# Routing and norm jobs at other units, expert loads after the last row pieces, four buffers for places and weights

**Trace summary.** How to read it: one execution, slowest core, us unless ns; L and a number is a source line. 1 busy time by engine, 2 the same in 40 slices (tenths; PEclk the granted TensorE clock), 3 DMA queues, 4 the chain that set the end, 5 groups by cost and what they waited for, 6 DMA issues and landing times. The chain is left out here.

```text
span 1665.2 us, 30755 instructions
## 1 busy us (share of the span) xinstructions
PE 1465.2 (88%) x9786; PEld 1009.9 (61%) x9787; DVE 938.7 (56%) x2169; ACT 800.1 (48%) x1625; POOL 668.8 (40%) x708
## 2 busy tenths in 40 slices
PE   3899999999969999779999999997729999999994
PEld 2555565555448888645565555553327787888873
DVE  2777767776537777467778877775322222222221
ACT  1366556566725555326556555554414443444431
POOL 3353545444213323345565666553322232323321
PEclk9799999999979999779999999998859999999997
DMA  7432333223024353333343343344562323233234
GB/s 139 150 99 87 99 98 97 77 90 100 26 73 148 131 166 133 121 115 107 109 127 112 114 132 121 107 128 161 199 253 33 51 48 48 45 51 49 47 51 121
DMA packets 175506, 173.29 MB, mean 104 GB/s; under 512 B 47776, under 2 KB 159776, under 8 KB 174240
## 3 DMA queue, kind: packets, MB, share of 16 engines
q1 hardware_dynamic: 151168, 133.09, 26.5%
q0 software_dynamic: 13296, 18.00, 6.1%
q10 hardware_dynamic: 10928, 20.73, 3.7%
HBM read 105.73 MB, written 70.20 MB: 106 GB/s over the span
## 5 line engine op out<-in xcount | busy, mean ns | idle before, releaser
L976 DVE TENSOR_REDUCE ffn_maxes<-ffn_row 128x1 f32<-128x384 f32 (+3 forms) x352 | 216.3, 635 | 99.3 <-PE ffn_row L500 98.0
L976 DVE TENSOR_REDUCE self_maxes<-self_row 128x1 f32<-128x384 f32 (+3 forms) x352 | 213.1, 637 | 96.2 <-PE self_row L500 93.4
L672 ACT ACTIVATE ffn_probs<-ffn_key 128x512 f32<-128x512 f32 (+1 forms) x352 | 187.3, 558 | 125.5 <-PE ffn_key L512 122.1
L1658 POOL DMA_INDIRECT result_rows<-y_sb,expert_meta x71 | 114.9, 1619 | 300.3 <-DVE y_sb L1755 263.5
L672 ACT ACTIVATE self_probs<-self_key 128x512 f32<-128x512 f32 (+1 forms) x352 | 186.2, 558 | 100.1 <-PE self_key L512 96.6
L497 PE MATMUL ffn_row<-k_rows,ffn_q_rows 96*128 96x384 bf16 (+3 forms) x512 | 134.5, 316 | 31.1 <-DMA k_rows<-ffn_parts 17.7
L497 PE MATMUL self_row<-k_rows,self_q_rows 96*128 96x384 bf16 (+3 forms) x512 | 133.0, 313 | 20.4 <-DVE self_maxes L976 12.0
L1075 POOL TENSOR_SCALAR_AFFINE_SELECT self_probs<-self_probs 128x512 f32<-128x512 f32 x128 | 80.5, 635 | 165.0 <-ACT self_probs L672 165.0
L1721 ACT ACTIVATE y_sb<-expert_ht 128x512 f32<-128x512 f32 x71 | 42.5, 598 | 207.5 <-PE expert_ht L1684 207.5
L1710 PE MATMUL expert_out<-x_sb,y_sb 128*128 x568 | 134.2, 379 | 0.8 <-ACT y_sb L1721 0.8
L512 PE MATMUL ffn_key<-ffn_q_rows,k_rows 98*128 98x256 bf16 (+3 forms) x512 | 130.4, 308 | 2.9 <-DMA ffn_q_rows<-ffn_max 1.6
(11 more groups left out here) (319 smaller groups left out, 3452.3 us busy)
## 6 DMA issues: line engine op xcount, KB each, us to landing
split_weights<-y_sb SPq DMA_DIRECT2D x64, 256.0 KB, 2.6
hidden_w<-split_weights ACTq DMA_DIRECT2D x8, 2048.0 KB, 15.5
self_q_rows<-self_parts SPq DMA_DIRECT2D x192, 64.0 KB, 2.3
k_rows<-self_parts SPq DMA_DIRECT2D x192, 64.0 KB, 2.3
ffn_q_rows<-ffn_parts SPq DMA_DIRECT2D x192, 64.0 KB, 2.3
k_rows<-ffn_parts SPq DMA_DIRECT2D x192, 64.0 KB, 2.3
y_sb<-sorted_rows SPq DMA_DIRECT2D x71, 128.0 KB, 2.1
y_sb<-in_L_ffn_w_dram SPq DMA_DIRECT2D x32, 256.0 KB, 3.3
```

Source lines behind the costliest of these rows:

```text
L672: act.activation(probs[g % 2][:, at:at + len(heads) * n], key_ps[(u + g) % 2][:, 0:len(heads) * n], ACT.Exp, scale=DK ** -0.5).then_inc(ex ...
L976: dve.tensor_reduce(maxes[g % 2][:, heads[0]:heads[-1] + 1, qt], row_ps[step % ROW_BANKS][:, 0:len(heads) * n].rearrange("p (h n) -> p h n ...
L1658: pool.indirect_dma_start(out=result_dram, out_offset=bass.IndirectOffsetOnAxis(ap=meta[k][:, 0:1].bitcast(U32), axis=0), in_=result[k], i ...
```

**Starting point.**

| what | us |
|---|---|
| median of 3 runs | 1664.54 (1663.66 to 1668.94) |
| the profiled execution, its own time | 1666.99 |
| its span in the profile | 1665.2 |
| PE busy | 1465.2 (88%) |
| PE weight loads busy | 1009.9 (61%) |
| DVE busy | 938.7 (56%) |
| ACT busy | 800.1 (48%) |
| POOL busy | 668.8 (40%) |

**Reference program.**

```python
x = x + self_attention(layernorm(x))               # 16 heads of 16, causal
x = x + cross_attention(layernorm(x), ctx_1024)     # one head
h = layernorm(x, ln1_scale, ln1_shift)              # the "ffn" layer
x = x + attention(h, wq, wk, wv, wo, bo)            # 16 heads of 16, causal
h = layernorm(x, ln2_scale, ln2_shift)
scores = h @ gate_w                                 # 8 experts
topk_scores, topk_idx = top_k(scores, 2); topk_probs = softmax(topk_scores)
out_e = (silu(h @ w1[e]) * (h @ w2[e])) @ w3[e]     # hidden width 512, for the two chosen experts
x = x + sum over the two of topk_probs * out_e
```

**Patch.** It does six things. The statistics of layer norm for a sequence, one job at (0, 6) of the body before it, become three jobs at (2, 3), (2, 6) and (2, 7) of the body before that one; the first sequence keeps one job at (0, 6). The routing jobs from the gate product to the scaled weights move to later units. The first two expert loads are issued at the end of group 2 of the last sequence, once all row pieces are in, and not at the end of group 1, once the parts are in DRAM. The pool makes the padding row at the start of group 1 of the last body (and not after the last scatter), and the row of indices at the start of the phase. In the expert stage, places and weights (`meta`) have four buffers, the load of a tile's `meta` waits for the scatter of the tile four before it and not two, and the loops of all engines take four tiles a turn.

```diff
@@ ATT_HOOKS
-    (0, 6): [("stats1", 1, None)],
+    (0, 6): [("stats0", 1, None)],
-    (2, 3): [("mt1", 0, 1)],
+    (2, 3): [("mt1", 0, 1), ("stats1", 2, None)],
+    (2, 6): [("stats2", 2, None)],
+    (2, 7): [("stats3", 2, None)],
@@ ROUTE_HOOKS
-    (1, 1): [("gt0", -2, 0)],
-    (1, 2): [("logits", -2, None)],
-    (1, 3): [("top", -2, None)],
-    (1, 4): [("top_at", -2, None)],
-    (1, 5): [("expert_of", -2, None)],
-    (1, 6): [("one_hot", -2, None), ("ratio", -2, None), ("w3", -2, None)],
-    (1, 7): [("chosen", -2, None)],
-    (1, 10): [("denom", -2, None)],
-    (2, 0): [("first", -2, None)],
-    (2, 1): [("second", -2, None)],
-    (2, 2): [("scaled", -2, None)],
+    (1, 4): [("gt0", -2, 0)],
+    (1, 5): [("logits", -2, None)],
+    (1, 6): [("top", -2, None), ("w3", -2, None)],
+    (1, 7): [("top_at", -2, None)],
+    (1, 8): [("expert_of", -2, None)],
+    (1, 9): [("ratio", -2, None)],
+    (1, 10): [("one_hot", -2, None)],
+    (2, 0): [("chosen", -2, None), ("denom", -2, None)],
+    (2, 1): [("first", -2, None)],
+    (2, 2): [("second", -2, None), ("scaled", -2, None)],
@@ load_experts
-                    if (c, g) == (NSEQ - 1, 1):
+                    if (c, g) == (NSEQ - 1, 2):
...
-                        for half in range(2):
-                            act.wait_ge(parts_out[(NSEQ - 1) % 2][half], NSEQ // 2 * 32)
+                        for rows in rows_in:
+                            act.wait_ge(rows, NSEQ * (16 * 2 * len(QROWS)))
                         load_expert(0)
                         load_expert(1)
@@ make_table, VectorE
-                    dve.wait_ge(pads_made, 3)
+                    dve.wait_ge(made, MADE_ALL)
@@ GpSimd, start of the phase
+                    pool.iota(route["tile_expert"][:], pattern=[[1, MT + 1]], base=0, channel_multiplier=0)
@@ GpSimd, body
                     for g, row, key, pvg in slots(c, kind):
+                        if (c, g) == (NSEQ + 1, 1):
+                            make_pads()
@@ GpSimd, after the bodies
-                    pool.wait_ge(misc_free[0], turns.before(NSEQ, "ut3") + 1)
-                    pool.memset(pad_row, 0.0).then_inc(pads_made, 1)
...
@@ expert_phase
-        meta = sb("meta", [P, ROW - D])
+        meta = [mem.take(f"expert_meta{i}", [P, ROW - D]) for i in range(4)]
...
-                    wait(sp, stored[k], (j - k) * 8)
-                    sp.dma_start(meta[k][:], sorted_dram[bass.ds(row(j), P), D:ROW]).then_inc(meta_in[k], 16)
+                    if not isinstance(j, int) or j >= 4:
+                        wait_apart(sp, stored[k], (j - k) * 8 - 16, consts["passed"]["sp"])
+                    sp.dma_start(meta[m][:], sorted_dram[bass.ds(row(j), P), D:ROW]).then_inc(meta_in[m], 16)
```

More of the change, by code:

```diff
@@ L375, in hooks @@
             for job, off, bank in table.get((g, step), []):
-                if 0 <= c + off < NSEQ:
+                if 0 <= c + off < NSEQ and (job != "stats0" or c == -1):
                     turn = turns.before(c, job) if bank is not None else None
@@ L767, in ln_stats, with ln_stats_of, ln_stats_end @@
                 def ln_stats(b, n, src):
+                    ln_stats_of(b, src, 0)
+                    ln_stats_of(b, src, 1)
+                    ln_stats_end(b, n)
+                def ln_stats_of(b, src, half):
+                    for t in range(2 * half, 2 * half + 2):
+                        ins = dve.bn_stats(stats[:, t, :], src(t))
+                    if half == 1:
+                        ins.then_inc(ln_steps, 1)
+                def ln_stats_end(b, n):
                     base = b * LN_ALL + n * 4
-                    for t in range(TT):
-                        ins = dve.bn_stats(stats[:, t, :], src(t))
-                    ins.then_inc(ln_steps, 1)
                     wait_apart(dve, ln_steps, base + 1, passed["dve"])
@@ L991, in body @@
                                     max_to_parts(b, int(job[2]))
+                                elif job == "stats0":
+                                    if first:
+                                        wait_apart(dve, x_in[0], 16, passed["dve"])
+                                    ln_stats(b, 0, xt)
                                 elif job == "stats1":
                                     if first:
-                                        wait_apart(dve, x_in[1 - parity], (b - (1 - parity)) * 8 + 16, passed["dve"])
-                                    ln_stats(b, 0, xt)
+                                        wait_apart(dve, x_in[b % 2], (b // 2 + 1) * 16, passed["dve"])
+                                    ln_stats_of(b, xt, 0)
+                                elif job == "stats2":
+                                    ln_stats_of(b, xt, 1)
+                                elif job == "stats3":
+                                    ln_stats_end(b, 0)
                                 elif job == "norm1" and kind == PRO:
@@ L1063, in route_job, with make_pads @@
                                                 in_=rows_of(b)[:, t, :], in_offset=None).then_inc(scattered[b % 2], 16)
+                def make_pads():
+                    pool.wait_ge(misc_free[0], turns.before(NSEQ, "ut3") + 1)
+                    pool.memset(pad_row, 0.0).then_inc(pads_made, 1)
+                    pool.wait_ge(pads_made, 1)
+                    pool.iota(pad_row[:, PLACE:PLACE + 1].bitcast(I32), pattern=[[0, 1]], base=NT * P, channel_multiplier=1).then_inc(pads_made, 1)
                 def body(c, kind, parity):
                     for g, row, key, pvg in slots(c, kind):
+                        if (c, g) == (NSEQ + 1, 1):
+                            make_pads()
                         for step in range(NU):
@@ L1121, in _ @@
                 if not first:
-                    pool.wait_ge(misc_free[0], turns.before(NSEQ, "ut3") + 1)
-                    pool.memset(pad_row, 0.0).then_inc(pads_made, 1)
-                    pool.wait_ge(pads_made, 1)
-                    pool.iota(pad_row[:, PLACE:PLACE + 1].bitcast(I32), pattern=[[0, 1]], base=NT * P, channel_multiplier=1).then_inc(pads_made, 1)
-                    pool.iota(route["tile_expert"][:], pattern=[[1, MT + 1]], base=0, channel_multiplier=0).then_inc(pads_made, 1)
                     for i in range(2):
@@ L1581, in expert_phase @@
         passed, passed_act = consts["passed"]["pool"], consts["passed"]["act"]
-        rows_in, meta_in = [sem(f"rows_in{i}") for i in range(2)], [sem(f"meta_in{i}") for i in range(2)]
+        rows_in, meta_in = [sem(f"rows_in{i}") for i in range(2)], [sem(f"meta_in{i}") for i in range(4)]
         rows_high, rows_low = sem("rows_high"), sem("rows_low")
@@ L1596, in copy_out, with each_tile @@
             eng.wait_ge(copied_out[half], NSEQ // 2 * 16)
[L1598 to L1604, removed]
+        def each_tile(eng, first, emit):
+            for j in range(first, 4):
+                emit(j, j % 2, j % 4)
+            with eng.Fori(0, (MT - 7) // 4) as i:
+                for m in range(4):
+                    emit(i * 4 + (4 + m), m % 2, m)
             for j in range(MT - 3, MT):
-                emit(j, j % 2)
+                emit(j, j % 2, j % 4)
         def parts(j):
@@ L1613, in parts @@
                     j if not static or j >= 0 else None)
-        assert MT % 2 == 1
+        assert (MT - 7) % 4 == 0
         with nc.Block() as block:
@@ L1625, in load, with load_meta, tile @@
                     sp.dma_start(rows[k], sorted_dram[bass.ds(row(j), P), 0:D]).then_inc(rows_in[k], 16)
-                def load_meta(j, k):
-                    wait(sp, stored[k], (j - k) * 8)
-                    sp.dma_start(meta[k][:], sorted_dram[bass.ds(row(j), P), D:ROW]).then_inc(meta_in[k], 16)
-                def tile(j, k):
+                def load_meta(j, k, m):
+                    if not isinstance(j, int) or j >= 4:
+                        wait_apart(sp, stored[k], (j - k) * 8 - 16, consts["passed"]["sp"])
+                    sp.dma_start(meta[m][:], sorted_dram[bass.ds(row(j), P), D:ROW]).then_inc(meta_in[m], 16)
+                def tile(j, k, m):
                     if not isinstance(j, int) or j + 2 <= MT - 1:
@@ L1636, in tile @@
                         load(j + 2, k)
-                    load_meta(j, k)
+                    load_meta(j, k, m)
                 load(0, 0)
                 load(1, 1)
[L1641 to L1647, removed]
+                each_tile(sp, 0, tile)
                 copy_out(sp, 0)
@@ L1651, in _, with scatter @@
             def _(pool):
-                def scatter(j, k):
+                def scatter(j, k, m):
                     pool.wait_ge(result_done, j + 1)
                     wait(pool, stored[1 - k], (j - k) * 8 + (16 if k else 0))
-                    wait_apart(pool, meta_in[k], (j - k) * 8 + 16, passed)
-                    pool.indirect_dma_start(out=result_dram, out_offset=bass.IndirectOffsetOnAxis(ap=meta[k][:, 0:1].bitcast(U32), axis=0),
```

(17 more changed lines are left out.)

**Forecast.** TensorE was taken to bound both attention phases and the expert stage; savings in the waits before it, 9 + 6.5 + 8 + 2 = 25.5 us, gave 1639 us, with a range of 1625 to 1652.

**Outcome.** Run time went down by 3.2%.

The changed kernel takes 1613.66 us (median of 4 runs, 1610.68 to 1615.29) against 1665.52 us of the kernel before, measured beside it (4 runs). The ratio is 0.9684, with a 95% interval of 0.9661 to 0.9707: 52 us faster. The forecast was 1639 us, with a range down to 1625.

The account below looks back on a forecast made before the run.

Parts of the forecast that it names:

- The expert stage: In the expert stage, row loads no longer queue behind a blocked load of places; 2 us gained of 3.8 left.
- The job tables: In both attentions, moved statistics and routing leave crowded units in pieces; 8 of 25 us of waits on maxima gained.
- The fear that the statistics between the splits of q and k cost 1 us in each body: In 16 bodies, VectorE loses about 1 us each; part of the slower case, 1674 us, chance of slower 0.03.
- The expert loads: Before the last row scores, held-back loads remove an 11.0 us gap; the maxima exchange takes 2 back, net 9 us.
- The entry of the expert stage: Before the first row load, table and zero rows precede the last scatters; the load moves to about 1234.5, gaining 6.5 us.

**Why the prediction was wrong.**

The direction was right, and the time was 25 us too high. The main cause of the measured 52 us is a pair: four buffers for places and weights in the expert stage, worth 27 us when made alone (ratio 0.9838), and the new places of the statistics and routing jobs, worth 21 us alone (0.9871). The forecast had 2 and 8 us for them.

**The expert stage, the step that failed most.** The forecast saw that row loads stood behind a blocked load of places and weights, but sized this wrongly, at 2 us: it took the waits of TensorE for row transfers (28.0 us), took off the entry (24.2 us), and held the 3.8 us left for all that the blocked queue could cost. The stage lost 24 us. With loops of four tiles and two buffers the kernel was no faster than before (1.0026); with the four buffers it gained 27 us, and the stretch from the first to the last turn fell from 386.0 to 360.8 us. So it is the buffers. The load of a tile's places and weights waited in SyncE's queue until the scatter of the tile two before had landed, and the next row load stood behind it. The waits of SyncE's own queue in the kernel before, from 1243 to 1630 us, show it:

```profile
SPq L1622 <- DMA result_rows<-y_sb,expert_meta: 206.4, 67, 10.4
```

So a row load was issued 2.7 us ahead of the turn that reads the rows (the median), and took 2.1 us to land; with four buffers it was issued 9.0 us ahead. From turn to turn, which is where TensorE transposes the rows of a tile, a tile took 5.51 us on average (386.0 us over 70), the quickest 5.16; after, 5.17 on average. The 0.35 us of each tile were to be had from the intervals between turns. TensorE's waits listed half of them: 3.8 us for rows and 8.2 us as "issue", in which the profile names no releaser and which the forecast left out; both are gone with four buffers. The other half stood as busy time, 370.9 us before and 360.0 us after for the same 1,790 matmuls. The Trainium skill says in "Perfetto Trace Analysis", section "Tensor Engine Instruction (MATMUL, LD_WEIGHTS)", that the profiler computes the end of a TensorE instruction and doesn't observe it. These traces agree: the durations of the matmuls in this stretch add up to 656 us before and 654 us after, almost the same, and only their overlap changed, so 10.9 of the 23.8 us stood in the profile as busy time.

**The job tables: a part of the mechanism, and too small.** The forecast looked at the 25.1 us in which TensorE waits for the row maxima, and counted 8 us as gained by moving the statistics and routing jobs. The new tables alone gave 21 us, of which the waits for the maxima make 11.2 (to 3.7 us in the self-attention and 10.2 in the last layer); a wait for the routing logits, 4.0 us, went too. In the self-attention a body went from 52.4 to 51.1 us: its first two groups give 1.8 us, since the burst of statistics is out of them, and the third takes 0.4 back. That is 8 us in all. In the last layer an undisturbed body went from 57.2 only to 56.7 us: 1.8 us given and 1.3 taken back in the third group, where the statistics now run. The rest there is in two places that the forecast had not looked at. The first two bodies fell from 96.4 to 91.0 us: the first ran at a mean granted clock of 0.80 before, with the clock last at its lower level 21 us after the first row score, and at 0.93 with the new tables, where it is back at the upper level after 6 us. All three traces with the statistics moved show this gain (91.0 to 91.6 us) and none of the five without (95.9 to 96.4). And single bodies of the kernel before ran at a lower granted clock (0.97 and 0.94 in two stretches of 57 us), about 4 us in the trace. Such bodies stand in all six traces with the routing jobs at their old places, one to three of them, and in the two with the new places there is one and none; that points to the routing jobs, but two traces don't show it. The fear that the statistics between the splits of q and k cost 1 us in each body was near: 0.4 and 1.3 us are taken back in the third group, less than the first two groups give.

**The expert loads: as forecast, 9 us said and 7 measured alone (0.9959, interval 4 to 10 us).** Held back until the last q and k pieces had landed, the first two expert loads no longer delay these. The 11.0 us gap went, and the exchange of maxima, whose 8 KB now meet the 4 MB, gave 3.3 us back in place of 2. The Trainium skill says in "Trainium Kernel Development and Optimization", section "Key Constraints", that transfers issued from SP, ACT and POOL run on the same 16 DMA engines and interleave. The traces agree: the pieces and the maxima were issued by SyncE, the 4 MB by ScalarE. Before, 11 of the 12 pieces were issued behind the 4 MB and landed 10 to 14 us after their issue, where 2.3 us is usual; after, the store of the maxima took 7.0 us in place of 1.4. TensorE waited 11.0 us for the one and 3.3 us for the other.

**The entry of the expert stage, a step that was false: 6.5 us said, none measured.** Moving the table and the padding rows ahead of the last scatters, alone, gave a ratio of 1.0019 (0.9997 to 1.0042). The forecast held that after the last scatter 3 us would do for its landing and the end of the phase. In the changed kernel the landing takes 4.4 us (1202.1 to 1206.5), probably because the padding rows are written at the same time, GpSimd then drains for 5.3 us, and the first row load follows a microsecond later: 10.9 us in all after the last scatter, and 9.9 before. Before, SyncE was ready to leave the phase at 1240.1, with the padding rows landed, and GpSimd after its drain at 1238.4: the padding rows had hidden GpSimd's own way out, which is nearly as long.

**What to carry to other kernels.**

Read the waits of the queue that issues the transfers, not only those of the engine that bounds: a wait in it for one transfer holds up every later one, and at a steady pace it may show on the bounding engine as hardly any wait (here 3.8 us named of 24). Compare the mean period of a loop with its shortest; here the difference, 0.35 us, times 70 was the 24 us that were to be had. Before a chain at the end of a phase is shortened, follow every engine to its last instruction, for the second longest chain sets what is gained: GpSimd's left 2 us, not 6.5, and lengthened when the padding rows ran beside it.

**What the runs showed of the hardware.**

- GpSimd took 5.3 us to drain at the end of the phase with the indirect scatters, in all traces that were read for it, and 0.7 us at the end of the self-attention, where it had issued none; SyncE took 7 ns there. The line of the changed kernel (ns, min/median/max of two):

```profile
L399 POOLq DRAIN  x2: 717/3002/5287, 451.0 to 1206.7; - x2
```

That the scatters are what makes it long wasn't tried.

- The granted clock fell in some bodies of the same steady work and not in others: in the kernel before 0.97 and 0.94 for two stretches of 57 us, with 1.00 around them, and up to 3 us a body with it. The profiled execution of the kernel with the statistics alone took 15 us more than the median of its ten; three such bodies, of 59.1, 60.5 and 58.0 us, make a part of it. What sets the fall off is left open.
